# Logit products of two attention heads as 64-row tiles side by side, in a gated cross-attention and expert layer on one core

## The chip, the cores and the metric

The kernel runs on one core of a Trainium2 chip. The metric is device time in microseconds (us) of one execution. The kernel before was timed three times: 414.6, 415.75 and 416.56 us, median 415.75 us.

## The reference

The input `x` is 4 batches of 256 tokens by 256 features. Two gated sublayers follow each other:

```python
x = x + tanh(g_xattn) * attention(layernorm(x), ctx, pos)   # 32 heads of 8, 256 queries x 256 keys per batch
x = x + tanh(g_ffn)   * experts(layernorm(x))               # 64 experts, top 8, capacity 128, inner size 96
...
q = rope(x @ Wq, pos);  k = rope(ctx @ Wk, pos);  v = ctx @ Wv
w = softmax(q @ k.T / sqrt(8));  attn = (w @ v) @ Wout + bout
```

The experts add, for each token, eight weighted results of `down(silu(gate(x)) * up(x))`.

## The kernel before

**Stages.** A prologue loads inputs and prepares batch 0 (to about 29 us). Then come 32 attention *steps*, 8 per batch (groups `g` 0 to 7 of four heads each), and three tail steps, to about 228 us. Then the last residual, the last routing, and from about 273 us a loop over 64 experts, and at the end a sum of the terms (to 413 us). Steps are numbered here 0 to 31 through all batches, so that step 9 is batch 1, group 1. The middle two batches run from a hardware loop (`regions`), with the same code for both.

**How a head is put into a matmul.** To keep float32 accuracy in bfloat16 products, queries and keys are split into bfloat16 parts, and each head takes `PARTS` = 64 of them (six parts of 8, two rows for the subtracted maximum, and padding). So 128 partitions hold two heads. `t1` (L531) transposes the split queries and keys of four heads into `psT1`, a bank of 1024 bfloat16 columns: the first 512 are queries, the last 512 keys. ScalarE evacuates it in `evac_qk` (L744) by three copies: queries to `qT`, and keys twice 64 partitions to `kT`, each head's keys at its own 256 columns; the other 64 partitions of these columns stay zero from a memset on GpSimd (L1267). With these zeros one matmul of 128 rows and 512 columns gives the logits of both heads.

**A step.** In step `g`, TensorE (`step`, L595) works on four groups at once. In this order it

1. waits for `qk_ready`, transposes the next group (`t1`, 8 transposes), and makes `logits` 0 and 1 of this group (one per tile of 128 queries, into `psS[0]` and `psS[1]`);
2. transposes the queries of the group before again, now with its maxima in them (`t2`), and does a side job (`do`: projections and transposes of the next batch, or output projection and routing of the batch before);
3. `logits` 2, `shifted` 0, `logits` 3, `shifted` 1, where `shifted` makes transposed logits with the maximum subtracted, of the group two before, two matmuls of 256 columns per head into `psST`;
4. a side job, then `pv` (16 matmuls in column tiles of 32, of the group three before), `shifted` 2 and 3, `ot` (two transposes of what `pv` gave), and a third side job.

`need` makes each `logits` wait for the maximum two before it (`max_done`), each `shifted` for the exponential two before it (`exp_done`), and `ot` for ScalarE's copy of `psO` (`evac_ot`, L764).

VectorE (L1122) takes the four maxima (`row_max`, L951), copies `qm` (L979; in some groups ScalarE does, L762), writes the maxima into the split queries (`store_max`, L961 and L964), normalises (`norm`, L971 and L973), and does the side work written out in `BESIDE` between them: the split of the next queries (`split_q`, L932 to L944), the residual and layer norm, the choice of experts, the places. ScalarE (L798) does `evac_qk`, the copy for the first side job, `expo` 0 and 1, `evac_ot`, `expo` 2 and 3 (L757), the last copy. Every engine works strictly in the order of its program.

GpSimd (L1341) rotates queries and keys of the next batch (`rotate`, `turn`, L361 to L367), and after the routing of a batch writes its rows into `slots` by 16 indirect DMAs (`scatter`, L1327). In the two middle batches, the rotation of the next queries comes behind the 16 DMAs of the batch before, and `split_q` part 0 in group 3 waits for it. In the last batch, the root of the last layer norm (`root`, L1299) comes behind 13 of the 16 DMAs.

Of the kernel before, what the change touches and what calls it, by code (L numbers as in the profile page):

```python
# [23 lines left out]
P = 128  # L24
F32 = mybir.dt.float32
BF16 = mybir.dt.bfloat16
U32 = mybir.dt.uint32
I32 = mybir.dt.int32
ALU = mybir.AluOpType
ACT = mybir.ActivationFunctionType  # L30
AX = mybir.AxisListType

PARTS = 64
PROD = 48
MAXROWS = 50
# [42 lines left out]
def flamingo(nc, x, ctx_1024, fside_BxSx2_0, g_xattn, g_ffn, L0_xattn_Wq, L0_xattn_Wkv, L0_xattn_Wout,  # L78
             L0_xattn_bout, L0_ffn_router_weight, L0_ffn_gate_up_proj, L0_ffn_down_proj, out):
    B, N, D = x.shape  # L80
# [34 lines left out]
    with ExitStack() as ctx:  # L115
# [34 lines left out]
        qT = sb("qT", [P, 4, 2 * N], BF16)  # L150
        kT = sb("kT", [P, 4, 2, 2 * N], BF16)
# [216 lines left out]

        def parts_of(buf, b):

            size = TB * H * PARTS
            return buf[:, bass.ds((b % 2) * size, size)].rearrange("p (n r d) -> p n r d", r=PARTS // HD, d=HD)
# [98 lines left out]
        def _(pe):  # L471
# [73 lines left out]
            def logits(b, g, j):  # L545

                t, ct = j % 2, j // 2
                need(pe, max_done, b * H + 4 * g + j - 1)
                pe.matmul(psS[t][:], qT[:, g % 4, ct * N + t * P:ct * N + (t + 1) * P], kT[:, g % 4, ct, :],  # L549
                          start=True, stop=True).then_inc(s_full, 1)  # L550
# [11 lines left out]
            def shifted(b, g, j):  # L562

                h, ct = j % 2, j // 2
                if j == 0:
                    pe.wait_ge(qm_ready, b * G + g + 1)
                need(pe, exp_done, b * H + 4 * g + j - 1)
                for kc in range(TB):
                    last = pe.matmul(psST[h][:, kc * N:(kc + 1) * N],  # L569
                                     kT[:, g % 4, ct, h * N + kc * P:h * N + (kc + 1) * P],  # L570
                                     qm[:, g % 2, ct * N:(ct + 1) * N], start=True, stop=True)
                last.then_inc(st_full, 1)
# [22 lines left out]
            def step(region, b, g):  # L595
# [3 lines left out]
                if new:  # L599
                    pe.wait_ge(qk_ready, b * G + g + 1)  # L600
                    if g < G - 1:
                        t1(b, g + 1, b % 2)
                    elif region != "last":
                        t1(b + 1, 0, (b + 1) % 2)
                    logits(b, g, 0)
                    logits(b, g, 1)
# [6 lines left out]
                if new:  # L613
                    logits(b, g, 2)
                if two:
                    shifted(*two, 0)
                if new:
                    logits(b, g, 3)
                if two:
                    shifted(*two, 1)  # L620
# [4 lines left out]
                if two:  # L625
                    shifted(*two, 2)
                    shifted(*two, 3)
# [90 lines left out]
        def _(act):  # L718
# [25 lines left out]
            def evac_qk(n, slot):  # L744
                act.wait_ge(t1_full, n + 1)
                act.copy(qT[:, slot, :], psT1[:, 0:2 * N])  # L746
                for h in range(2):
                    last = act.copy(kT[64 * h:64 * h + 64, slot, :, h * N:(h + 1) * N],  # L748
                                    psT1[64 * h:64 * h + 64, 2 * N:4 * N].rearrange("p (c n) -> p c n", c=2))
                last.then_inc(qk_ready, 1)  # L750

            def expo(b, g, j):
# [4 lines left out]
                act.activation(probs[:, g % 2, j * 2 * N:(j + 1) * 2 * N], psST[j % 2][:], ACT.Exp,  # L757
# [129 lines left out]
        def _(dve):  # L887
# [58 lines left out]
            def row_max(b, g, j):  # L946
# [3 lines left out]
                t, ct = j % 2, j // 2  # L950
                dve.tensor_reduce(nmax[:, g % 2, t, 2 * ct:2 * ct + 2], psS[t][:].rearrange("p (h k) -> p h k", h=2), AX.X, ALU.max,  # L951
# [277 lines left out]
        def _(pool):  # L1229
# [36 lines left out]
            pool.memset(k16[:, :, PROD:MAXROWS], 1.0)  # L1266
            pool.memset(kT[:].bitcast(F32), 0.0).then_inc(pads, 1)  # L1267
# [126 lines left out]
```

## Time and profile before

| | |
|---|---|
| median of three runs | 415.75 us |
| the profiled execution | 414.76 us, its span 412.8 us |
| PE busy | 283.6 us (69%), 2110 matmuls |
| DVE busy | 259.3 us (63%) |
| ACT busy | 220.9 us (53%) |
| POOL busy | 194.7 us (47%) |

The span is from the first to the last instruction; 1.96 us of the execution lie around it. PE is TensorE's matmuls, PEld its weight loads, DVE VectorE, ACT ScalarE and POOL GpSimd. The shares are means over stages that differ, and matmul ends are modelled, so that a matmul in a dense row is busy for longer than the distance from it to the next.

### The profile page before, as it was taken

What the parts mean: (1) busy time and instruction counts of PE and PEld (TensorE: products, weight loads), DVE (VectorE), ACT (ScalarE), POOL (GpSimd) and SP (SyncE); (2) the same over time, 40 slices, a digit from 0 to 9 for tenths busy, and PEclk for the clock granted to TensorE, in tenths of its full rate; (3) what the DMA queues carried; (4) which work ended last, traced back from release to release, by engine and by line L of the source; (5) the groups of instructions that cost most, each with busy time, mean ns of one, the idle gap of its engine ahead of it and who ended that gap; (6) DMA issues with size and microseconds to landing.
All of it is one profiled execution on the core that took longest, in us unless ns stands there. A gap on an engine that the chain in (4) does not pass through costs nothing. (4 is left out here: it accounts for less than half of the span.)

```text
span 412.8 us, 7897 instructions
## 1 busy us (share of the span) xinstructions
PE 283.6 (69%) x2110; PEld 195.8 (47%) x2110; DVE 259.3 (63%) x664; ACT 220.9 (53%) x485; POOL 194.7 (47%) x218
## 2 busy tenths in 40 slices
PE   3529689998889957889888330059999999960000
PEld 1325334654546534545554220049999999950000
DVE  4459966779687649787774240016656665633997
ACT  2457779895988947989877020004454555540000
POOL 6683711046226793157305756705666666670000
PEclk9999979999999989999999855559999999995555
DMA  7999999500009998024201349679998777437941
GB/s 209 388 400 379 249 217 217 176 2 2 0 2 303 340 344 274 10 76 153 79 2 70 123 163 298 205 233 322 329 398 295 240 225 230 148 105 306 425 159 38
DMA packets 54156, 83.95 MB, mean 203 GB/s; under 512 B 5730, under 2 KB 48075, under 8 KB 53104
## 3 DMA queue, kind: packets, MB, share of 16 engines
q1 hardware_dynamic: 46960, 64.44, 49.5%
q0 software_dynamic: 7168, 19.17, 12.5%
q8 instruction: 13, 0.21, 0.2%
q14 instruction: 15, 0.12, 0.1%
HBM read 42.41 MB, written 42.99 MB: 207 GB/s over the span
## 5 line engine op out<-in xcount | busy, mean ns | idle before, releaser
L951 DVE TENSOR_REDUCE nmax<-psS 128x2 f32<-128x512 f32 x128 | 83.6, 682 | 19.5 <-PE psS L549 19.4
L1363 POOL DMA_INDIRECT terms<-ye,xe x64 | 62.2, 972 | 40.0 <-issue 37.3
L757 ACT ACTIVATE probs<-psST 128x512 f32<-128x512 f32 x128 | 70.7, 599 | 11.2 <-PE psST L569 10.2
L1327 POOL DMA_INDIRECT slots<-rows,idx x48 | 47.4, 987 | 20.6 <-issue 16.1
L549 PE MATMUL psS<-kT,qT 128*128 128x512 bf16 x128 | 45.3, 396 | 13.3 <-DVE nmax L951 13.3
L678 PE MATMUL psST<-wgu,xeT 128*128 (+1 forms) x256 | 54.0, 334 | 0.0
L569 PE MATMUL psST<-qm,kT 128*128 128x256 bf16 x256 | 45.7, 281 | 1.4 <-ACT probs L757 1.1
L671 PE MATMUL psS<-identf,xe 128*128 128x128 f32 x128 | 25.8, 285 | 28.2 <-DMA xe<-slots 28.2
L1188 DVE COPY xeT<-psS 128x256 f32<-128x256 f32 x64 | 27.2, 424 | 28.6 <-PE psS L671 26.1
L861 ACT ACTIVATE sg<-psST 128x96 f32<-128x96 f32 x64 | 16.1, 251 | 53.8 <-PE psST L678 53.8
L867 ACT ACTIVATE ye<-psT,xe 128x256 f32<-128x256 f32 x64 | 30.4, 475 | 22.0 <-PE psT L690 21.6
L678 PEld LDWEIGHTS psST<-wgu,xeT 128*128 128x128 f32 x256 | 41.7, 197 | 0.4 <-DVE xeT L1188 0.4
L671 PEld LDWEIGHTS psS<-identf,xe 128*128 128x128 f32 x128 | 24.8, 196 | 31.7 <-issue 28.3
L690 PE MATMUL psT<-wd,hT 96*128 (+1 forms) x128 | 38.2, 381 | 0.0
L1193 DVE TENSOR_TENSOR hsb<-psST,sg 128x96 f32<-128x96 f32 x64 | 16.5, 258 | 34.5 <-ACT sg L861 34.5
L748 ACT COPY kT<-psT 64x512 bf16<-64x512 bf16 x64 | 37.2, 582 | 0.4
L582 PE MATMUL psO<-probs,vaug 128*32 128x256 f32 x512 | 36.0, 400 | 0.7 <-ACT probs L757 0.7
L1221 DVE TENSOR_REDUCE total<-fin 128x256 f32<-128x2048 f32 x8 | 28.7, 3586 | 10.6 <-DMA fin<-terms 10.6
L569 PEld LDWEIGHTS psST<-qm,kT 128*128 128x128 bf16 x256 | 22.3, 99 | 25.6 <-ACT probs L757 12.7
L549 PEld LDWEIGHTS psS<-kT,qT 128*128 128x128 bf16 x128 | 11.5, 98 | 26.3 <-DVE nmax L951 25.4
L746 ACT COPY qT<-psT 128x512 bf16<-128x512 bf16 x32 | 19.0, 593 | 8.1 <-PE psT L541 7.9
L541 PE MATMUL psT<-identb,qsp 128*128 128x128 bf16 x128 | 14.2, 228 | 10.2 <-DVE qsp L944 7.6
(165 smaller groups left out, 495.2 us busy)
## 6 DMA issues: line engine op xcount, KB each, us to landing
slots<-zrow SPq DMA_DIRECT2D x1, 12288.0 KB, 37.6
xe<-slots SPq DMA_DIRECT2D x64, 192.0 KB, 3.6
wgu<-in_L_ffn_gate_up_proj SPq DMA_DIRECT2D x24, 384.0 KB, 6.1
terms<-zrow SPq DMA_DIRECT2D x8, 1024.0 KB
fin<-terms SPq DMA_DIRECT2D x8, 1024.0 KB, 11.8
wd<-in_L_ffn_down_proj SPq DMA_DIRECT2D x4, 1536.0 KB, 24.0
wgu<-in_L_ffn_gate_up_proj SPq DMA_DIRECT2D x2, 1536.0 KB, 13.6
terms<-ye,xe POOLq DMA_INDIRECT x64, 3.4
```

The costliest lines, as they stand in the source:

```text
L549: pe.matmul(psS[t][:], qT[:, g % 4, ct * N + t * P:ct * N + (t + 1) * P], kT[:, g % 4, ct, :], start=True, stop=True).then_inc(s_full, 1)
L569: last = pe.matmul(psST[h][:, kc * N:(kc + 1) * N], kT[:, g % 4, ct, h * N + kc * P:h * N + (kc + 1) * P], qm[:, g % 2, ct * N:(ct + 1) * ...
L582: last = pe.matmul(psO[32 * j:32 * j + 32, 0:N], vaug[:, kc, (4 * g + j) * VCOLS:(4 * g + j + 1) * VCOLS], probs[:, g % 2, (2 * j + kc) * ...
L671: last = pe.transpose(bank_xT[par][:, c * C:(c + 1) * C], xe[:, r, c:D:DC], identf[:])
L678: last = pe.matmul(bank_gu[par][:, 0:I2], xeT[:, par, c * C:(c + 1) * C], wgu[:, e, c * I2:(c + 1) * I2], start=(c == 0), stop=(c == DC - 1))
L690: pe.matmul(bank_y[par][:, 0:D], hT[0:I, par, :], wd[0:I, e, :], start=True, stop=True).then_inc(y_full, 1)
L748: last = act.copy(kT[64 * h:64 * h + 64, slot, :, h * N:(h + 1) * N], psT1[64 * h:64 * h + 64, 2 * N:4 * N].rearrange("p (c n) -> p c n", ...
L757: act.activation(probs[:, g % 2, j * 2 * N:(j + 1) * 2 * N], psST[j % 2][:], ACT.Exp, scale=SCALE).then_inc(exp_done, 1)
L867: act.activation(ye[:, r % YES, :], bank_y[r % 2][:, 0:D], ACT.Copy, scale=xe[:, r, bass.ds(D + e, 1)]).then_inc(ye_ready, 1)
L951: dve.tensor_reduce(nmax[:, g % 2, t, 2 * ct:2 * ct + 2], psS[t][:].rearrange("p (h k) -> p h k", h=2), AX.X, ALU.max, negate=True).then_i ...
L1327: pool.indirect_dma_start(out=slots, out_offset=bass.IndirectOffsetOnAxis(ap=idx[:, t, k:k + 1], axis=0), in_=there[:, t, :], in_offset=No ...
L1363: pool.indirect_dma_start(out=terms, out_offset=bass.IndirectOffsetOnAxis(ap=xe[:, e % RING, ID + e:ID + e + 1].bitcast(U32), axis=0), in_ ...
```

## The change

Queries and keys now share one tile `qk` with the layout of `psT1`, so that `evac_qk` is a single copy of 1024 columns. The zeros beside the keys, and their memset, are gone. A matmul now takes the 64 partitions of one head alone: `logits` makes two matmuls of 256 columns per head (one per tile of queries), the bank `psS[h]` now belongs to a head and no longer to a tile of queries. `shifted` takes 64 partitions too. Matmuls of the two halves alternate: head 0 and head 1 of the same product in `both_heads`, or `logits` of one head with `shifted` of the other in `logits_beside`. Both waits of such a pair stand ahead of its first matmul. In order that the two halves differ in `logits_beside`, `shifted` and `expo` take head 1 first. The amount of VectorE work is the same.

```diff
-        qT = sb("qT", [P, 4, 2 * N], BF16)
-        kT = sb("kT", [P, 4, 2, 2 * N], BF16)
+        qk = sb("qk", [P, 4, 2 * 2 * N], BF16)
+        qT, kT = qk[:, :, 0:2 * N], qk[:, :, 2 * N:4 * N]
...
+            def wait_logits(b, g, j):
                 need(pe, max_done, b * H + 4 * g + j - 1)
-                pe.matmul(psS[t][:], qT[:, g % 4, ct * N + t * P:ct * N + (t + 1) * P], kT[:, g % 4, ct, :],
-                          start=True, stop=True).then_inc(s_full, 1)
+            def logits(b, g, j, t):
+                h, ct = j % 2, j // 2
+                ins = pe.matmul(psS[h][:, t * N:(t + 1) * N], qT[rows_of_head(h), g % 4, ct * N + t * P:ct * N + (t + 1) * P],
+                                kT[rows_of_head(h), g % 4, ct * N:(ct + 1) * N], start=True, stop=True)
+                if t == TB - 1:
+                    ins.then_inc(s_full, 1)
...
+            def shifted(b, g, j, kc):
+                h, ct = other_head(j), j // 2
+                ins = pe.matmul(psST[h][:, kc * N:(kc + 1) * N],
+                                kT[rows_of_head(h), g % 4, ct * N + kc * P:ct * N + (kc + 1) * P],
+                                qm[rows_of_head(h), g % 2, ct * N:(ct + 1) * N], start=True, stop=True)
+                if kc == TB - 1:
+                    ins.then_inc(st_full, 1)
+            def both_heads(make, wait, at, j):
+                wait(*at, j)
+                wait(*at, j + 1)
+                for part in range(TB):
+                    make(*at, j, part)
+                    make(*at, j + 1, part)
+            def logits_beside(new, j, old, i):
+                if new:
+                    wait_logits(*new, j)
+                if old:
+                    wait_shifted(*old, i)
+                for part in range(TB):
+                    if new:
+                        logits(*new, j, part)
+                    if old:
+                        shifted(*old, i, part)
...
-                    logits(b, g, 0)
-                    logits(b, g, 1)
+                    both_heads(logits, wait_logits, (b, g), 0)
...
-                if new:
-                    logits(b, g, 2)
-                if two:
-                    shifted(*two, 0)
-                if new:
-                    logits(b, g, 3)
-                if two:
-                    shifted(*two, 1)
+                here = (b, g) if new else None
+                logits_beside(here, 2, two, 0)
+                logits_beside(here, 3, two, 1)
...
-                    shifted(*two, 2)
-                    shifted(*two, 3)
+                    both_heads(shifted, wait_shifted, two, 2)
...
-                act.copy(qT[:, slot, :], psT1[:, 0:2 * N])
-                for h in range(2):
-                    last = act.copy(kT[64 * h:64 * h + 64, slot, :, h * N:(h + 1) * N],
-                                    psT1[64 * h:64 * h + 64, 2 * N:4 * N].rearrange("p (c n) -> p c n", c=2))
-                last.then_inc(qk_ready, 1)
+                act.copy(qk[:, slot, :], psT1[:]).then_inc(qk_ready, 1)
...
-            pool.memset(kT[:].bitcast(F32), 0.0).then_inc(pads, 1)
```

## Rows read from the trace of the kernel before

**Rows 1.** Windows by stage: length; PE, PEld, DVE, ACT, POOL busy; clock; DMA share; GB/s.

```profile
29.00:124.00 95.00, 82.47 (x670) 46.58 (x670) 75.42 (x175) 76.56 (x156) 30.18 (x29) 0.95 0.56 144
124.00:150.00 26.00, 23.71 (x199) 14.08 (x198) 14.64 (x36) 21.37 (x44) 19.98 (x20) 1.00 0.99 328
150.00:221.00 71.00, 60.30 (x560) 34.93 (x560) 58.38 (x171) 56.61 (x117) 29.15 (x33) 0.98 0.32 110
```

**Rows 2.** Group of the maxima: busy us, mean ns of one, idle before, releaser.

```profile
L951 DVE TENSOR_REDUCE nmax<-psS 128x2 f32<-128x512 f32 x128 | 83.6, 682 | 19.5 <-PE psS L549 19.4
```

**Rows 3.** Timeline of step 26: start us, us, instruction, and idle before it.

```profile
187.18 0.39 PE L541 MATMUL psT<-identb,qsp 128*128 128x128 bf16 x4
...
187.63 0.59 PE L549 MATMUL psS<-kT,qT 128*128 128x512 bf16 x2
187.83 0.59 ACT L746 COPY qT<-psT 128x512 bf16<-128x512 bf16 x1
...
188.04 1.29 DVE L951 TENSOR_REDUCE nmax<-psS 128x2 f32<-128x512 f32 x2 [0.20 <-PE psS L549]
...
188.31 1.17 ACT L748 COPY kT<-psT 64x512 bf16<-64x512 bf16 x2
...
189.39 0.39 PE L549 MATMUL psS<-kT,qT 128*128 128x512 bf16 x1
189.40 0.32 PEld L569 LDWEIGHTS psST<-qm,kT 128*128 128x128 bf16 x2
189.50 1.13 ACT L757 ACTIVATE probs<-psST 128x512 f32<-128x512 f32 x2
...
189.62 0.38 PE L569 MATMUL psST<-qm,kT 128*128 128x256 bf16 x2
...
189.93 1.07 PE L582 MATMUL psO<-probs,vaug 128*32 128x256 f32 x16
...
190.93 0.61 PE L569 MATMUL psST<-qm,kT 128*128 128x256 bf16 x4
191.07 0.37 ACT L766 COPY otsb<-psO 128x256 f32<-128x256 f32 x1 [0.43 <-PE psO L582]
...
191.49 0.44 PE L592 MATMUL psO<-identf,otsb 128*128 128x128 f32 x2
...
191.77 0.39 PE L541 MATMUL psT<-identb,qsp 128*128 128x128 bf16 x4
```

**Rows 4.** Groups by line: ScalarE copies of 1024 and 512 columns.

```profile
L776 ACT CAST ksp<-ksb 128x1024 bf16<-128x1024 f32 (+1 forms) x4 | 4.2, 1047 | 0.0
...
L777 ACT CAST ksp<-ksb 128x512 bf16<-128x512 f32 (+1 forms) x4 | 2.5, 628 | 0.0
```

**Rows 5.** Timeline ahead of step 0, behind the evacuation of the first keys.

```profile
29.19 0.58 PE L541 MATMUL psT<-identb,qsp 128*128 128x128 bf16 x4 [2.00 <-ACT kT L748]
```

**Rows 6.** Timeline of step 5, where TensorE waits for the exponentials.

```profile
60.67 1.09 ACT L757 ACTIVATE probs<-psST 128x512 f32<-128x512 f32 x2
...
61.33 0.88 PE L569 MATMUL psST<-qm,kT 128*128 128x256 bf16 x4 [0.77 <-ACT probs L757]
```

**Rows 7.** Timeline of step 9, TensorE and the side job `q`.

```profile
79.34 1.12 PE L494 MATMUL psX<-wq,xT 128*128 128x256 f32 x4
...
80.30 0.38 PE L549 MATMUL psS<-kT,qT 128*128 128x512 bf16 x1
```

**Rows 8.** Window of step 12 at the lower clock (one of three such stretches).

```profile
101.00:104.50 3.50, 3.50 (x27) 1.92 (x26) 2.61 (x10) 1.89 (x4) 0.00 (x0) 0.52 0.02 5
```

**Rows 9.** Timeline of step 12, `pv` at the lower clock.

```profile
101.09 1.92 PE L582 MATMUL psO<-probs,vaug 128*32 128x256 f32 x16
```

**Rows 10.** Timeline of GpSimd and VectorE: first of 16 scatters, and who waits behind.

```profile
125.13 1.24 POOL L1327 DMA_INDIRECT slots<-rows,idx  x1 [2.54 <-issue]
...
150.05 0.23 DVE L932 COPY qsp<-zeros 128x128 bf16 x1 [5.41 <-POOL qsb L367]
```

**Rows 11.** Timeline of VectorE after the last step.

```profile
238.23 0.73 DVE L1013 TENSOR_SCALAR rows_last<-xall,mv,rstd 128x256 f32<-128x256 f32 x2 [4.28 <-POOL rstd L1299]
```

More of the change, by code:

```diff
@@ L367, in turn, with other_head @@
             eng.tensor_tensor(buf[:], one, other, ALU.add).then_inc(done, 1)
+        def other_head(j):
+            return 1 - j % 2
         def parts_of(buf, b):
@@ L543, in t1, with rows_of_head @@
                 last.then_inc(t1_full, 1)
-            def logits(b, g, j):
-                t, ct = j % 2, j // 2
+            def rows_of_head(h):
+                return slice(PARTS * h, PARTS * h + PARTS)
+            def wait_logits(b, g, j):
                 need(pe, max_done, b * H + 4 * g + j - 1)
-                pe.matmul(psS[t][:], qT[:, g % 4, ct * N + t * P:ct * N + (t + 1) * P], kT[:, g % 4, ct, :],
-                          start=True, stop=True).then_inc(s_full, 1)
+            def logits(b, g, j, t):
[4 more added lines that the diff above has]
+                    ins.then_inc(s_full, 1)
             def t2(b, g, par):
@@ L560, in t2, with wait_shifted @@
                 last.then_inc(t2_full, 1)
-            def shifted(b, g, j):
-                h, ct = j % 2, j // 2
+            def wait_shifted(b, g, j):
                 if j == 0:
@@ L567, in shifted @@
                 need(pe, exp_done, b * H + 4 * g + j - 1)
[L568 to L572, printed above, removed]
+            def shifted(b, g, j, kc):
[21 more added lines that the diff above has]
+                        shifted(*old, i, part)
             def pv(b, g):
@@ L756, in expo @@
                     need(act, pv_done, b * G + g - 1)
-                act.activation(probs[:, g % 2, j * 2 * N:(j + 1) * 2 * N], psST[j % 2][:], ACT.Exp,
+                h = other_head(j)
+                n = 2 * (j // 2) + h
+                act.activation(probs[:, g % 2, n * 2 * N:(n + 1) * 2 * N], psST[h][:], ACT.Exp,
                                scale=SCALE).then_inc(exp_done, 1)
@@ L949, in row_max @@
                     need(dve, m_ready, b * G + g - 1)
-                t, ct = j % 2, j // 2
-                dve.tensor_reduce(nmax[:, g % 2, t, 2 * ct:2 * ct + 2], psS[t][:].rearrange("p (h k) -> p h k", h=2), AX.X, ALU.max,
+                h, ct = j % 2, j // 2
+                dve.tensor_reduce(nmax[:, g % 2, :, 2 * ct + h], psS[h][:].rearrange("p (t k) -> p t k", t=TB), AX.X, ALU.max,
                                   negate=True).then_inc(max_done, 1)
@@ L1265, in _ @@
             pool.memset(k16[:, :, MAXROWS:PARTS].bitcast(F32), 0.0)
-            pool.memset(k16[:, :, PROD:MAXROWS], 1.0)
-            pool.memset(kT[:].bitcast(F32), 0.0).then_inc(pads, 1)
+            pool.memset(k16[:, :, PROD:MAXROWS], 1.0).then_inc(pads, 1)
             pool.wait_ge(sin_done, 1)
```

## The prediction, made before the changed kernel ran

> **What bounds the kernel now.** I read the page of the profile first (the busy share of each engine), then windows by stage, the groups by line, and the timeline of single steps. The whole span is 412.8 us, and the change touches only the attention steps. From step 0 to the routing of batch 1 (29 to 124 us) DVE is busy for 75.4 of 95 us, ACT for 76.6, PE for 82.5; from 150 to 221 us it is 58.4, 56.6 and 60.3 of 71 us [rows 1]. No engine is full, so the step is a chain that runs through several of them, and what a shorter instruction is worth depends on whether it stands on that chain.
>
> The chain is read in a step with few side jobs, step 26, from one `t1` to the next (4.59 us) [rows 3]: `t1` to the first logits 0.45 (eight transposes, 0.056 apart); to the first maximum 0.41; two maxima and the start of `logits` 3, 1.35; to `shifted` 1, 0.23; to `pv` 0.31; `pv` to `shifted` 2, 1.00; to `ot` 0.56, because `ot` waits for ACT's copy, which waits for `pv`; to the next `t1` 0.28. The sum is 4.59. So VectorE's two maxima, 0.68 each [rows 2], and TensorE take turns. `evac_qk` runs beside them: it ends at 189.48, the exponentials run to 190.6, and `pv` still holds TensorE until 190.9 [rows 3]. ACT is a bound only where other copies make `evac_qk` late: in step 5 `shifted` 2 waits 0.77 us for the first exponential [rows 6], and step 6 follows suit.
>
> Two stretches take no gain at all. GpSimd writes the rows of batch 1 with 16 DMAs from 125.13, 1.28 us apart, and only then rotates the next queries; VectorE waits 5.41 us for them, to 150.05 [rows 10]. From the routing of batch 1 (124.0) to 150.05 the time is GpSimd's. And after the last step VectorE waits 4.28 us for `root`, which stands behind 13 such DMAs [rows 11]; so the end is counted from the routing of batch 3, at 221 us, and the tail steps don't count. What lies behind it (experts, sums) keeps its length.
>
> **The change part by part.**
>
> *The copy.* Three copies take 1.65 us from 187.83 to 189.48 [rows 3]. The new one has 1024 columns. The trace has no PSUM copy that long; the copies from SBUF go from 0.628 to 1.047 for 512 more columns, 0.42 [rows 4], and 0.59 + 0.42 is 1.01. Gain 0.64 us of ACT per step, of which counts: the first keys, for which TensorE does wait (2.00 us idle) [rows 5]: -0.64. Step 5: the second exponential ends at 61.76 [rows 6] and would end at 61.12, so both `shifted`, ACT's copy and `ot` come 0.6 earlier. Step 6 has `evac_qk` late by a cast of 1.05; I find -0.34 there before `pv` binds. Together -1.6. In the other steps the cover is `pv` and the maxima; without it each would give up to 0.64.
>
> *Two halves at once.* The trace has no matmul of 64 rows. The nearest rows are the column tiles of `pv`: matmuls of 256 columns in the full array follow each other at (0.61 - 0.38)/2 = 0.115, and one is busy for 0.38 - 0.11 = 0.27; the 16 matmuls of `pv`, as long and in float32, are busy for 1.07 us in all, less than 16 times 0.115 [rows 3]. So tiles of one mode do run at once. Four halves in two pairs then need 0.22 where `logits` and `shifted` needed 0.22 + 0.22; one after the other they need 0.44. I take the pairs, as the column tiles are the nearest row. The signal for the first maximum now comes from the third matmul, 0.11 + 0.27 after the first, as late as the end of the 512 columns before (0.38): no gain there. What remains on the chain of step 26 is `logits` 3 with `shifted` 1: -0.22. `logits` 2 with `shifted` 0 is hidden by the second maximum, `shifted` 2 and 3 by ACT's copy of `psO`.
>
> *The switch of tiling.* From `shifted` 1 to `pv` 189.62 + 0.22 = 189.84 becomes 189.93: 0.1 us, while `t1` to `logits` shows no gap [rows 3]. The step had two such borders, `pv` in and out, and they stay. New ones: `t1` to `logits` 0 (on the chain, +0.1), `logits` 1 to `t2` (hidden by the wait for the maximum, unless a side job fills it), into `logits` 2 after a side job, and `shifted` to `ot` (hidden behind the copy). I take 0.1 each, some 25 of them on the chain. Bounds: nothing below, since the first weights may load before the array is empty, and 0.27 above, the busy time of a whole matmul, by which the sum below would be 25 times 0.17 less good, +0.9.
>
> The Trainium skill (TensorEngine Tiling (Array Packing), Key Properties) states that a change of the tiling mode drains TensorE, which speaks against a step with seven borders in place of two. The rows at `pv` show 0.1 of it; drained to the modelled end of the last matmul, each border would cost 0.27 - 0.11 = 0.16, and the sum below would be -1.9 in place of -3.4.
>
> *The waits.* `shifted` 2 now waits for the second exponential as well. In step 26 that ends about 190.6, before `pv` is out; in step 5 the shorter copy pays for it (counted). `logits` 0 now waits for the last maximum of the step before; only step 1 is late by it, 0.1. The waits of `logits_beside` were passed before in the same order. What is queued behind them is TensorE's own `t2` and `pv`, whose readers are ACT and VectorE. VectorE's maxima read as many columns as before: 0.
>
> *The memset.* GpSimd ran it long ahead of the first use, in idle time behind which it waits for the sines: 0. DMAs and queues of SP are not touched.
>
> **The sum**, step by step. To the routing of batch 1: first copy -0.64; steps 5 and 6 -0.94; clean steps 2, 7, 8, 10, 14: -0.22 + 0.10 = -0.12 each, -0.60. Step 9 has job `q` ahead of `logits` 2 (79.34, logits at 80.30 [rows 7]), and TensorE is the chain throughout: three pairs -0.66, three borders +0.3, so -0.36 (`q_a` leaves no idle to hide in). Steps 4 and 12 fall to the lower clock, where `pv` takes 1.92 for 1.07 [rows 9]; columns take twice as long, and two pairs instead of one count: -0.5 and -0.4. Steps 1, 3, 11, 13 pay for borders and have VectorE's side work behind them: +0.29 +0.07 +0.07 +0.10 = +0.53. Steps 0 and 15 are VectorE's: 0. Together -2.9. Steps 16 to 19: 0 (GpSimd). From 150 us: step 20 -0.3; 22, 24, 25, 26 at -0.12, -0.48; 21, 28, 29 +0.1 each; 23, 27, 30, 31 nothing, VectorE has no gap in them. Together -0.5. In all -3.4 us. The profiled execution (414.76, of it 412.8 span and 1.96 around it) would be 411.4; it lies 1.0 under the median, so the median goes from 415.75 to 412.4 us, 0.8% faster. About 0.5%, 2.1 us, is what a measurement of this kernel can tell from no change.
>
> **The rivals.**
>
> *The halves don't overlap* (slower). A weight load of a half must then wait for the half's own matmul. For it: there are 16 loads a step for `logits` and `shifted` in the place of 12, all in pairs, and no 64-row pair is in the trace. Against it: a load of L569 lies inside the matmul before it in the same rows, 189.40 in 189.39 to 189.78 [rows 3]. Then no pair gains (each gives back 0.22) and the first maximum comes 0.11 later. The 9 clean steps change from -0.12 to +0.2, +2.9 in all; step 9 +0.66; the three cold steps +1.4; the others +1.0. That is -3.4 + 6.0 = +2.6: 418.3 us. It decides as soon as a pair takes over 0.35 instead of 0.22. The Trainium skill (TensorE: Matmul & The Clock Gate, Part 3) states that a weight load overlaps matmuls in flight only where the row group differs. By that rule the second pair would wait for its weights, and this rival would hold; the row above speaks against it.
>
> *The lower clock spreads.* The clock has fallen three times in the steps, each time after a stretch in which TensorE mostly waited; one such stretch has PE at 0.52 [rows 8] and costs about 1.4 us (`pv` 0.85 of it [rows 9], the rest in `shifted`, `ot`, `t1`). The change takes 0.86 us of streaming out of each step and so makes TensorE idler. Five more such stretches make +7.0 - 3.4 = +3.6: 419.4 us. Against it: in step 13, where it also waited long, the clock stayed up.
>
> *The gain is swallowed.* VectorE or GpSimd bound more steps than I counted: only the first copy, step 5 and the cold steps remain, -1.6: 414.2 us, no change by the measure.
>
> *Borders are free, and more.* Some 25 borders on the chain at 0.1 come back: -5.9: 409.9 us. For it: weights of one half may load while the other runs.
>
> **Chances.** The forecast 0.46, borders free 0.12, swallowed 0.17, no overlap 0.15, lower clock 0.10. Faster by over 0.5%: 0.42 of the first and 0.11 of the second, 0.53. Slower: 0.11 of no overlap and 0.07 of the clock, 0.18. The rest, 0.29, lies within 0.5%. Range 409.0 to 418.5: from free borders to no overlap; the forecast's own is 410.5 to 414.
>
> **What the profile will show.** Right: L951 still 0.68 and as many; one copy of 1.0 us per step instead of three; 256 matmuls of logits, starting in twos within some ns, pairs 0.11 apart; 0.1 between `t1` and logits; `pv` 0.2 sooner after `logits` 3; the GpSimd wait of VectorE in step 19 grown from 5.41 to about 6; the routing of batch 1 at 121.1 in place of 124.0, of batch 3 at 217.6 in place of 221. Wrong: halves 0.11 apart (no overlap), more than three stretches at the lower clock, or VectorE idle no less in clean steps.

## The result, and the profile after

The kernel got slower. The median of 20 runs is 417.73 us (414.87 to 420.98), beside 414.88 us for 20 runs of the kernel before (413.60 to 416.56); the ratio is 1.0064, with an interval of 1.0047 to 1.0082. The forecast was 412.4 us and faster, with 0.18 on slower. The time lies in the range (409.0 to 418.5), the forecast and its sign don't hold. The profiled execution took 418.99 us with a span of 417.2, in place of 414.76 and 412.8; it is one of the slower of its 20, so that the two traces lie 4.4 us apart and the medians 2.85.

The page of the profile after: busy time by engine, the granted clock in 40 slices, and the groups that answer to [rows 2, 3] (L978 was L951, L560 was L549, L584 was L569, L775 the three copies of L746 and L748).

```profile
PE 273.6 (66%) x2238; PEld 182.3 (44%) x2238; DVE 258.3 (62%) x664; ACT 202.2 (48%) x421; POOL 192.3 (46%) x217
...
PEclk9999989999779986899999955559999999995555
...
L978 DVE TENSOR_REDUCE nmax<-psS 128x2 f32<-128x512 f32 x128 | 83.8, 685 | 24.2 <-PE psS L560 23.9
...
L560 PE MATMUL psS<-qk 64*128 64x256 bf16 x256 | 38.4, 289 | 20.3 <-DVE nmax L978 20.0
...
L584 PE MATMUL psST<-qm,qk 64*128 64x256 bf16 x256 | 38.2, 289 | 3.0 <-ACT probs L784 2.9
...
L775 ACT COPY qk<-psT 128x1024 bf16<-128x1024 bf16 x32 | 32.5, 1017 | 9.7 <-PE psT L545 9.5
```

Every edit did what it says: ScalarE has 18.7 us less to do, one copy takes 1.017 us (forecast 1.01), the maxima take what they took (0.685 and 0.682). Yet VectorE waits 24.2 us for the logits, not 19.5.

**The step itself is as forecast.** The timeline of step 26 in the profile after, instructions in the order of their starts:

```profile
191.19 0.39 PE L545 MATMUL psT<-identb,qsp 128*128 128x128 bf16 x4
...
191.73 0.39 PE L560 MATMUL psS<-qk 64*128 64x256 bf16 x4
...
192.91 0.09 PEld L584 LDWEIGHTS psST<-qm,qk 64*128 64x128 bf16 x1
192.91 0.28 PE L560 MATMUL psS<-qk 64*128 64x256 bf16 x1 [0.45 <-DVE nmax L978]
192.91 0.28 PE L584 MATMUL psST<-qm,qk 64*128 64x256 bf16 x1
192.92 0.10 PEld L560 LDWEIGHTS psS<-qk 64*128 64x128 bf16 x1
...
193.03 0.27 PE L560 MATMUL psS<-qk 64*128 64x256 bf16 x1
193.03 0.27 PE L584 MATMUL psST<-qm,qk 64*128 64x256 bf16 x1
...
193.50 0.28 PE L560 MATMUL psS<-qk 64*128 64x256 bf16 x1 [0.20 <-DVE nmax L978]
...
193.83 1.07 PE L618 MATMUL psO<-probs,vaug 128*32 128x256 f32 x16
...
195.67 0.39 PE L545 MATMUL psT<-identb,qsp 128*128 128x128 bf16 x4
```

The two halves start together, the next pair 0.12 later. The transposes to the first logits take 0.54 where they took 0.45 [rows 3]: the border of tiling, +0.1. From `logits` 3 (193.50) to `pv` (193.83) it is 0.33 where it was 0.54: -0.21. From `t1` to `t1` the step takes 4.48 us for 4.59, so -0.11; the forecast had -0.12.

**Where the time went.** Windows by stretch: length; PE, PEld, DVE, ACT, POOL busy; granted clock; DMA share; GB/s. First the kernel before:

```profile
50.00:56.80 6.80, 5.23 (x30) 2.33 (x31) 4.22 (x8) 2.29 (x5) 1.40 (x1) 0.50 1.12 217
101.20:104.60 3.40, 3.40 (x26) 1.90 (x25) 2.51 (x9) 1.98 (x5) 0.00 (x0) 0.51 0.02 5
152.40:155.80 3.40, 2.77 (x10) 1.93 (x11) 3.37 (x6) 0.59 (x1) 3.25 (x4) 0.51 1.04 342
...
109.30:119.50 10.20, 9.30 (x94) 5.73 (x93) 7.13 (x27) 8.99 (x21) 1.61 (x2) 1.00 0.01 2
```

and the kernel after:

```profile
54.70:58.10 3.40, 3.40 (x30) 1.32 (x27) 1.45 (x4) 1.50 (x4) 0.00 (x0) 0.54 1.11 221
109.30:119.50 10.20, 9.77 (x69) 5.29 (x66) 5.24 (x22) 5.96 (x11) 1.15 (x1) 0.51 0.00 1
153.70:163.90 10.20, 8.27 (x54) 4.11 (x54) 8.59 (x21) 4.44 (x8) 5.91 (x5) 0.51 0.81 260
167.30:170.70 3.40, 3.40 (x27) 1.43 (x25) 0.99 (x4) 1.58 (x4) 0.00 (x0) 0.53 0.00 0
```

A clock of 0.5 is the 1.2 GHz level, 1.0 the level of 2.4 GHz. The windows at the lower level add up to 13.6 us of the steps in the kernel before and to 27.2 in the kernel after, which has four such stretches for three. In the same window, 109.3 to 119.5 us, TensorE gets through 69 matmuls and VectorE through 22 instructions, for 94 and 27 before: the same chain at half the clock.

The start holds a further stretch. The clock record says nothing ahead of its first event, and the page fills that with 1.00; the durations tell the level. The same transposes and the same job `q` of step 1, before:

```profile
33.37 0.39 PE L541 MATMUL psT<-identb,qsp 128*128 128x128 bf16 x4
...
34.68 1.08 PE L494 MATMUL psX<-wq,xT 128*128 128x256 f32 x4
```

and after:

```profile
33.72 0.63 PE L545 MATMUL psT<-identb,qsp 128*128 128x128 bf16 x4
...
35.66 1.93 PE L498 MATMUL psX<-wq,xT 128*128 128x256 f32 x4
```

By the clock record the clock rises at 32.9 us before and only at 37.4 after. So the loss sits in three places, by the first maximum of each step in both traces: steps 0 to 2, +2.0 us; steps 13 to 16, +2.5; steps 20 to 22, +2.5. Between them, from step 2 to 13, the kernel after gains 2.7 us, and the terms of the forecast for those steps make 2.5. That the two agree is luck: in these steps the kernel before is at the lower level for 10.2 us (50.0 to 56.8, 101.2 to 104.6) and the kernel after for 3.4, and with the clock held (below) the same steps gain 1.4.

### The profile page after: what moved, and what is told of

The parts are those of the page before. It is cut to its first block and busy times, and to the rows that moved or that the text cites. A ratio compares the mean times of both kernels' runs of the same rounds, so it can differ in the third digit from the quotient of the medians.

```text
span 417.2 us, 8162 instructions
## 1 busy us (share of the span) xinstructions
PE 273.6 (66%) x2238; PEld 182.3 (44%) x2238; DVE 258.3 (62%) x664; ACT 202.2 (48%) x421; POOL 192.3 (46%) x217
## 5 line engine op out<-in xcount | busy, mean ns | idle before, releaser
L978 DVE TENSOR_REDUCE nmax<-psS 128x2 f32<-128x512 f32 x128 | 83.8, 685 | 24.2 <-PE psS L560 23.9
L560 PE MATMUL psS<-qk 64*128 64x256 bf16 x256 | 38.4, 289 | 20.3 <-DVE nmax L978 20.0
L1215 DVE COPY xeT<-psS 128x256 f32<-128x256 f32 x64 | 27.2, 424 | 28.5 <-PE psS L700 26.2
L584 PE MATMUL psST<-qm,qk 64*128 64x256 bf16 x256 | 38.2, 289 | 3.0 <-ACT probs L784 2.9
L618 PE MATMUL psO<-probs,vaug 128*32 128x256 f32 x512 | 38.0, 418 | 0.7 <-ACT probs L784 0.7
L775 ACT COPY qk<-psT 128x1024 bf16<-128x1024 bf16 x32 | 32.5, 1017 | 9.7 <-PE psT L545 9.5
L560 PEld LDWEIGHTS psS<-qk 64*128 64x128 bf16 x256 | 11.2, 95 | 41.1 <-DVE nmax L978 34.1
L719 PEld LDWEIGHTS psT<-wd,hT 96*128 96x128 f32 x128 | 19.3, 191 | 2.5 <-DVE hT L1225 0.2
L618 PEld LDWEIGHTS psO<-probs,vaug 128*32 128x32 f32 x512 | 14.1, 115 | 14.2 <-issue 6.1
```

The costliest lines, as they stand in the source:

```text
L560: ins = pe.matmul(psS[h][:, t * N:(t + 1) * N], qT[rows_of_head(h), g % 4, ct * N + t * P:ct * N + (t + 1) * P], kT[rows_of_head(h), g % 4 ...
L584: ins = pe.matmul(psST[h][:, kc * N:(kc + 1) * N], kT[rows_of_head(h), g % 4, ct * N + kc * P:ct * N + (kc + 1) * P], qm[rows_of_head(h), ...
L618: last = pe.matmul(psO[32 * j:32 * j + 32, 0:N], vaug[:, kc, (4 * g + j) * VCOLS:(4 * g + j + 1) * VCOLS], probs[:, g % 2, (2 * j + kc) * ...
L719: pe.matmul(bank_y[par][:, 0:D], hT[0:I, par, :], wd[0:I, e, :], start=True, stop=True).then_inc(y_full, 1)
L775: act.copy(qk[:, slot, :], psT1[:]).then_inc(qk_ready, 1)
L978: dve.tensor_reduce(nmax[:, g % 2, :, 2 * ct + h], psS[h][:].rearrange("p (t k) -> p t k", t=TB), AX.X, ALU.max, negate=True).then_inc(max ...
```

## The experiments

Each kernel ran beside the kernel before on the same chip. Kernels that ran together (the first four below; the four of the unrolling; `after_uf2` to its three copies; the last four) are compared by their medians, the others by their ratios to the kernel before, whose medians were 415.26, 416.28, 415.72 and 414.95 us. "Unread matmuls" are products of an identity with itself, put where TensorE idles, into a bank that the next real matmul overwrites.

### Does the clock cost what the change should give?

```diff
+            def fill(bank, n):
+                for _ in range(n):
+                    pe.matmul(bank, identb[:], identb[:].unsqueeze(1).to_broadcast([P, 4, P]), start=True, stop=True)
...
+                            fill(psT2[:, :].bitcast(F32), 4 if g == 4 else 1)     # ahead of each t2
...
+            fill(psS[0][:], 14)                                                   # prologue
```

> The changed kernel with idle time of TensorE filled: 14 matmuls of 128x512 bfloat16 ahead of the first queries, one ahead of each t2 (four in group 4), and four ahead of the transposes of ynT in group 5; their results are overwritten unread. Clock theory (the change's own steps gain some 3 us, and what was lost are stretches at the lower clock: 32.9 to 37.4, 109 to 119, 153 to 164 and 167 to 170 us): the stretches at the lower clock within 29 to 221 us shrink to two or fewer, and the time falls by 5 to 9 us from the changed kernel, to 409 to 413 us. Rival (borders between tiling modes and joint waits cost it): no better than the changed kernel, about 418 us, or worse by the added matmuls.

> The same added matmuls in the kernel before. Clock theory: it has three such stretches of 3.4 to 6.8 us to lose, so 1 to 4 us faster than before, and 2.5 to 4 us slower than the changed kernel with the same filling, which is what the change is worth at one clock. Rival: equal to before or slower, and the filled changed kernel is slower than this one by the 2.9 us that separate the unfilled ones.

The changed kernel with them takes 415.57 us (ratio 0.9995, interval 0.9979 to 1.0011), the kernel before 415.82 (1.0014, 0.9997 to 1.0031). So matmuls that nobody reads make the changed kernel 0.7% faster, and do nothing for the kernel before. Both effects are smaller than was expected, and so is the difference between the two filled kernels (0.25 us for 2.5 to 4). The clock says why: in its steps the filled kernel before still has 13.6 us at the lower level (51.4 to 58.2, 150.4 to 157.2), as many as unfilled, and the filled changed one has as many too, in place of 27.2. The stretch of step 13 to 15 is gone (the filled changed kernel, its window):

```profile
109.00:119.60 10.60, 9.05 (x104) 4.98 (x103) 7.79 (x28) 9.04 (x20) 1.61 (x2) 1.00 0.01 2
```

From step 13 to 16 this kernel takes 0.6 us less than the kernel before, where the changed kernel takes 2.5 more. The stretch from 167.1 is gone as well. The others stayed (to 38.4, 55.4 to 58.8, 151.0 to 161.2), so the change wasn't yet measured at one clock.

```diff
-                pe.matmul(psS[t][:], qT[...], kT[:, g % 4, ct, :],
+                pe.matmul(psS[t][:, 0:N], qT[...], kT[:, g % 4, ct, 0:N],
...
-                    last = pe.matmul(psST[h][:, kc * N:(kc + 1) * N], ..., qm[:, g % 2, ct * N:(ct + 1) * N],
+                    last = pe.matmul(psST[h][:, kc * N:kc * N + P], ..., qm[:, g % 2, ct * N:ct * N + P],
...
+            for bank in (*psS, *psST):
+                pe.matmul(bank[:], identb[:], identb[:].unsqueeze(1).to_broadcast([P, 4, P]), start=True, stop=True)
```

The last two lines write the four banks once in the prologue, so that the columns left out hold something.

> The kernel before with half the columns in each logits matmul (256) and each shifted matmul (128), the other halves of the banks left as they were, so half of the logits are left out. It takes from TensorE as many columns as the change does by running two halves at once, but with full-array matmuls, no new border and no new wait. Clock theory: TensorE is idler, so the lower clock spreads as in the changed kernel: more than three stretches or longer ones, and the time is no better than before, 415 to 419 us. Rival (the 64-row tiles themselves, or their borders, cost the time): the clock stays as before and the time is 2 to 5 us under before, 410 to 413 us.

413.31 us (0.9965, 0.9938 to 0.9991). The clock did what was expected: the low stretches in the steps double, from 13.6 to 27.3 us, though the tiling is that of before. Making TensorE idler is enough to spread them. The time missed: it is 1.95 us under the kernel before, where 415 to 419 was expected. Shorter matmuls gave back more than the clock took, so that low stretches alone don't decide the sign.

```diff
-                act.copy(qk[:, slot, :], psT1[:]).then_inc(qk_ready, 1)
+                act.copy(qT[:, slot, :], psT1[:, 0:2 * N])
+                for h in range(2):
+                    last = act.copy(kT[64 * h:64 * h + 64, slot, :], psT1[64 * h:64 * h + 64, 2 * N:4 * N])
+                last.then_inc(qk_ready, 1)
```

> The changed kernel with the evacuation put back to three copies (queries, and twice 64 partitions of keys) into the new layout; the matmuls stay changed. Prediction's own account: the single copy is worth 1.6 us (first keys, steps 5 and 6), so this is 1 to 2 us slower than the changed kernel, some 419 us. Rival: the copy hides everywhere but at the first keys: 0.4 us or less; or the longer copy gives the clock another phase, and the difference is of either sign and larger than 2 us.

421.47 us (1.0146, 1.0110 to 1.0181), 0.8% above the changed kernel. The single copy seems to be worth more than its 1.6 us in the forecast, but the low stretches in the steps grew here too, from 27.3 to 34.1 us.

### Holding the clock

The places for unread matmuls differ between batches, and the middle two come from one hardware loop. So the loop was unrolled first:

```diff
-            with eng.Fori(1, B - 1) as b:
+            for b in range(1, B - 1):
```

> The kernel before with the loop over the two middle batches written out (a control for the next two; no register in its operands). t1 at the border of batches takes 1.05 us with registers and 0.61 without, so some 0.5 us per batch less: 1 to 2 us under before, stretches at the lower clock as in before.

> The changed kernel with the same loop written out, a control. Clock theory: still more time at the lower clock than the unrolled kernel before, and 2 to 5 us slower than it. Rival: slower than it by the borders alone, with as much time at the lower clock.

> The unrolled kernel before with matmuls whose results are overwritten unread, put where TensorE idles, by step: 32 in the prologue and 6 behind the first t1, one ahead of most t2, 5, 3 and 26 ahead of t2 in group 4 of batches 0, 1 and 2, some ahead of logits 2 and 3 in group 4 of batches 0 and 1, and 5, 5 and 3 ahead of ynT. Clock theory: no stretch at the lower clock from 29 to 221 us, or one; 2 to 5 us under its control.

> The same matmuls in the unrolled changed kernel. Clock theory: with the clock held, the change gives what the prediction counted, 2.5 to 4 us under the kernel before with the same filling, and 6 to 10 us under its own control; about 407 to 410 us. Rival (borders, joint waits): it stays level with or above the filled kernel before even where both clocks are high.

Unrolled, the kernel before takes 409.45 us, the changed one 411.24; with unread matmuls put by batch and group 406.25 and 405.81. The unrolling alone took off 6.8 us where 1 to 2 were expected. The unread matmuls give the kernel before 3.2 us and the changed one 5.4; the difference between the two, 0.44 us, is again smaller than the 2.5 to 4 that were expected. The clock of the first now stays up through all steps, but the changed one still has one low stretch in step 1, by which that step takes 5.00 us in place of 3.53. Five more unread matmuls in step 0 were tried against it, in both. The whole placement with them:

```diff
+PRO, AHEAD = 32, 6                                    # prologue; ahead of step 0
+AT_T2 = {(0, 4): 5, (1, 4): 3, (2, 4): 26}            # else 1, none in groups 1, 3, 4
+AT_Y = {1: 5, 2: 5, 3: 3}
+BESIDE_L = {(0, 0, 3): 1, (0, 4, 2): 7, (0, 4, 3): 4, (1, 4, 2): 3, (1, 4, 3): 2}
...
+                    fill(psX[:], 4 if region == "first" else 0)
```

> The unrolled, filled changed kernel with five more such matmuls in step 0 (one ahead of logits 3, four ahead of the transposes of xnT, where TensorE waits for VectorE). In the version without them the clock fell from 33.8 to 37.2 us and step 1 took 5.0 us in place of 3.5. Clock theory: that stretch goes, steps 1 to 3 keep up with the filled kernel before, and 1.5 to 2.5 us are gained, to some 403.5 us. Rival (something of the change itself makes steps 0 to 2 long, such as the wait for the last maximum ahead of logits 0): still 5 us for step 1, 405.8 us.

> The same five matmuls in the unrolled, filled kernel before, whose clock was high already. Clock theory: no change against the 406.25 us without them (within 0.3 us), and 2.5 to 3.5 us above the changed kernel with the same filling: the worth of the change at one clock as the prediction counted it. Rival: less than 1 us between the two.

Changed: 404.33 us (0.9730, 0.9709 to 0.9751); before: 406.38 (0.9780, 0.9758 to 0.9803). Windows over all steps, first the filled kernel before, then the filled changed one:

```profile
20.00:222.00 202.00, 185.44 (x1591) 105.33 (x1613) 151.99 (x397) 162.94 (x335) 94.07 (x103) 1.00 0.57 172
```

```profile
20.00:220.00 200.00, 171.51 (x1739) 88.09 (x1737) 152.83 (x397) 144.87 (x271) 94.19 (x102) 1.00 0.57 174
```

At one clock through all steps, the change makes the kernel 2.05 us faster, a little less than was expected (2.5 to 3.5). What it is worth against the same kernel without it, with the time at the lower level that it adds from 29 us to the last maximum of step 31, in one profiled execution of each (the durations tell the level ahead of the first event):

| both kernels | changed less unchanged, us | lower level, changed less unchanged, us |
|---|---|---|
| as they are | +2.85 | 35.7 - 17.5 = 18.2 |
| unrolled | +1.79 | 28.0 - 18.8 = 9.2 |
| with some unread matmuls, loop kept | -0.25 | 23.0 - 19.0 = 4.0 |
| unrolled, with more of them | -0.44 | 3.4 - 0 = 3.4 |
| the same, step 1 at the higher clock too | -2.05 | 0 - 0 = 0 |

The less time at the lower level the change adds, the more it is worth.

### What each part is worth at the held clock

```diff
-                for part in range(TB):
-                    make(*at, j, part)
-                    make(*at, j + 1, part)
+                for head in range(2):
+                    for part in range(TB):
+                        make(*at, j + head, part)
```

> The filled changed kernel with the matmuls of a pair in another order: both of one head, then both of the other, so that of four only the middle two can run at once. Borders, copy and waits stay. By the prediction's terms pv comes 0.11 us later behind logits 3 in each step where that is on the chain, some 16 of them: 1 to 2 us slower than the paired one. Rival (TensorE's share of the chain is covered by VectorE's maxima once the clock is high): 0.5 us or less.

> The filled changed kernel with the evacuation in three copies. With the clock held, the copy is worth what the prediction gave it: 0.64 us at the first keys and 0.94 in steps 5 and 6, so 1 to 2 us slower than with one copy. Rival: the 3.7 us between the unfilled versions (421.5 and 417.7) are the copy's own, and it is 3 us or more slower here too.

Without pairs (in `logits_beside` too) 404.81 us (0.9746), 0.5 more, and a span of 402.3, 0.5 less: pairing is worth nothing that shows, as the rival said. With three copies 408.72 us (0.9847, 0.9823 to 0.9871): the single copy is worth 4.4 us, or 3.4 by the spans, again as the rival said and not the 1 to 2 expected. That is more than the whole change, so with the 64-row matmuls alone it is slower than the filled kernel before, by 2.3 us.

One suspect was the joint wait of `shifted` 2 and 3:

```diff
-                    both_heads(shifted, wait_shifted, two, 2)
+                    for i in (2, 3):
+                        wait_shifted(*two, i)
+                        for part in range(TB):
+                            shifted(*two, i, part)
```

> The filled changed kernel (one copy) with shifted 2 and 3 made one after the other again, each behind its own wait. Theory (the joint wait puts ScalarE on the chain only where its copies are long): with one copy little is left to gain, within 0.7 us of the 404.33 us. Rival (joint wait costs by itself): 1 us or more under it.

> The same with the evacuation in three copies. Theory: the joint wait and three copies together cost the 4.4 us, so this falls from 408.7 to 405.5 to 407 us. Rival (the copies, or the borders, cost it without the wait): it stays at 408 us or more.

With the single copy 404.33 us: the joint wait costs nothing. With three copies 407.80 us: by the ratios to the kernel before (0.9831 and 0.9847) this is 0.7 us less, within the intervals, by the spans (404.5 and 406.2) 1.7. So the joint wait explains a part at most, less than was expected.

Last, the single copy under the matmuls of before, at 128 rows. The keys of both heads then share columns, so the logits of the two heads are summed, and the exponential's scale is set to 1e-6: the attention weights are left out.

```diff
-                pe.matmul(psS[t][:], qT[...], kT[:, g % 4, ct, :],
+                pe.matmul(psS[t][:], qT[...], kT[:, g % 4, :],
...
+                act.copy(qk[:, slot, :], psT1[:]).then_inc(qk_ready, 1)
...
-                               scale=SCALE).then_inc(exp_done, 1)
+                               scale=1e-6).then_inc(exp_done, 1)
```

> The filled kernel before, full-array matmuls and separate waits, with the single copy of 1024 columns. The keys of both heads then stand in the same columns with no zeros, and the exponential has a scale of 0.000001, so the attention weights are left out; as many matmuls, columns and copies as otherwise. The prediction's account of the copy: 1.6 us under the 406.38 us. Rival: the 4.4 us that the copy is worth in the changed kernel, so 402 us.

403.90 us (0.9734), span 401.4: no slower than the changed kernel with its clock held (404.33 us, 402.8), nor than that with separate waits, which ran beside it (404.33 us, 402.5). So at one clock the whole gain is the copy's, within what these medians tell. By its first maxima against the filled kernel before, it gains 0.63 us ahead of step 0, 0.75 from step 5 to 6, 0.22 to step 7; these are the three places of the forecast (0.64, 0.60, 0.34). And it gains 0.5 from step 15 to 16, 0.5 from 23 to 24, and 0.5 in three smaller pieces between steps 11 and 22, of which the forecast had nothing. Step 15 in the filled kernel before:

```profile
113.92 1.17 ACT L773 COPY kT<-psT 64x512 bf16<-64x512 bf16 x2
...
114.96 1.07 PE L601 MATMUL psO<-probs,vaug 128*32 128x256 f32 x16
115.12 0.58 ACT L787 COPY qm<-psT 128x512 bf16<-128x512 bf16 x1
...
115.60 1.09 ACT L782 ACTIVATE probs<-psST 128x512 f32<-128x512 f32 x2
...
116.26 0.88 PE L588 MATMUL psST<-qm,kT 128*128 128x256 bf16 x4 [0.23 <-ACT probs L782]
```

and with the single copy:

```profile
112.35 0.59 ACT L783 COPY qm<-psT 128x512 bf16<-128x512 bf16 x1
...
112.83 1.10 ACT L778 ACTIVATE probs<-psST 128x512 f32<-128x512 f32 x2
...
112.96 1.07 PE L601 MATMUL psO<-probs,vaug 128*32 128x256 f32 x16
...
113.96 0.61 PE L588 MATMUL psST<-qm,qk 128*128 128x256 bf16 x4
```

In this group ScalarE copies `qm` as well. Behind three copies it comes so late that the first exponential starts 0.64 us after `pv`, and `shifted` 2 waits for it, 1.30 us after `pv`. Behind one copy the exponential starts ahead of `pv`, and `shifted` 2 follows `pv` directly, after 1.00.

The best version was taken one step further, with 24 float32 matmuls ahead of the expert loop:

> The filled changed kernel with 24 float32 matmuls of 128x512 between the last routing and the expert loop, where TensorE idles for 28 us. The loop's first 4 us ran at the lower clock (two steps of gate and up in 1.65 and 1.29 us in place of 0.82 and 0.65); held high they give 1.5 to 2.5 us: 402 to 403 us.

404.63 us (0.9756): no gain, where 1.5 to 2.5 us were expected. The clock was high from 240.2 us, and fell at 264.0, just behind the start of the loop (first window ahead of it, second in it):

```profile
240.50:264.00 23.50, 19.52 (x48) 8.49 (x46) 0.03 (x1) 0.00 (x0) 14.51 (x15) 1.00 0.66 221
264.30:267.50 3.20, 3.20 (x12) 2.74 (x11) 1.17 (x4) 0.25 (x1) 0.00 (x0) 0.51 0.94 313
```

The loop's first matmul shows what came between:

```profile
263.45 1.24 PE L727 MATMUL psS<-identf,xe 128*128 128x128 f32 x4 [3.92 <-DMA xe<-slots]
```

The added matmuls were done at 259.5, and TensorE then waited 3.92 us for the first rows. So this run doesn't test a clock held up to the loop: for that the matmuls would have to go on until the rows are there.

The kernel that beats both is thus the changed one, unrolled and filled: 404.33 us, 2.7% under the kernel before.

## Why the prediction was wrong, step by step

**The step that failed is the sum.** It added terms that were all priced at the clock of the trace before, as if that clock stood however idle the change made TensorE. A second step failed beside it: the terms of the 64-row matmuls, -1.8 of the -3.4 us, brought nothing even at the held clock (see the borders below).

The forecast had the first of these as a rival, "the lower clock spreads", with five more stretches like the one of [rows 8], a price of 1.4 us each, and a time of 419.4 us. The traces show 13.6 us more at the lower level in the steps, about four times the window of [rows 8], and the later rise at the start. Against the -2.05 us of the change at a held clock, the +2.85 of the medians leaves 4.9 us for what the clock took, and the +4.4 of the two profiled spans 6.4 (an estimate, as the held kernels are unrolled and these are not); the rival had 7.0. So it named the cause, and its sign of being wrong, more than three stretches, came; its chance of 0.10 was too low. What was held against it ("in step 13, where it also waited long, the clock stayed up") was one place where the kernel before kept the level: there the changed kernel lost it, for 10.2 us. That this is the cause is shown, and not only a coincidence: unread matmuls take the stretch of steps 13 to 15 away and its loss with it, and with the clock held in all steps the sign turns.

**The copy, forecast -1.6 us:** measured -1.9 by the ratios and -3.1 by the spans under 128-row matmuls, and -4.4 (-3.4) under 64-row ones. The three terms were right together, 1.60 for 1.58. Left out were groups in which ScalarE is as full as in step 5, because it copies `qm` too. In step 15, which the forecast gave to VectorE, the cover of `pv` isn't there, and by the size of its gain not in step 23.

**Two halves at once, 0.22 for a pair of products:** right; pairs start 0.12 apart, the halves together. The Trainium skill (TensorE: Matmul & The Clock Gate, Part 3) lets a weight load overlap running matmuls only where the row group differs. The trace shows otherwise: the load of L560 at 192.92 lies inside the matmul of L560 in the same rows, 192.91 to 193.19. So the rival "no overlap" fell, as the row of `pv` had said.

**The borders, 0.1 each:** right in step 26 (0.09 there), so the array is not drained to the modelled end of its last matmul, which would have taken 0.16. So in a clean step pairs and borders leave -0.11, for a forecast of -0.12. But over all steps the 64-row matmuls bring nothing: at the held clock the kernel with 128-row matmuls and one copy is not slower. Of the forecast's -1.8 for them, 0.9 was for steps 4 and 12 at the lower clock, which has no place when the clock is held. The rest is gained in clean steps and lost in a few others. Two of them are steps 13 and 21, where the filled changed kernel loses 0.6 us each against the filled kernel before, for a forecast of 0.1 each. In step 13 of the filled changed kernel:

```profile
100.63 1.16 POOL L1305 TENSOR_TENSOR rt<-ksb,ksp 128x512 f32<-128x512 f32 x1 [0.29 <-ACT ksp L829]
100.64 1.30 DVE L1065 TENSOR_SCALAR rows<-xall,mv,rstd 128x256 f32<-128x256 f32 x1
...
102.91 0.74 PE L523 MATMUL psX<-identf,rows 128*128 128x128 f32 x4 [0.56 <-DVE rows L1065]
```

and of the filled kernel before:

```profile
101.94 0.40 DVE L1038 TENSOR_SCALAR rows<-xall,mv,rstd 128x256 f32<-128x256 f32 x1
102.14 1.22 POOL L1278 TENSOR_TENSOR rt<-ksb,ksp 128x512 f32<-128x512 f32 x1 [0.51 <-ACT ksp L802]
102.86 0.65 DVE L1038 TENSOR_SCALAR rows<-xall,mv,rstd 128x256 f32<-128x256 f32 x1
```

The first of VectorE's two instructions for the normalised rows takes 1.30 us where GpSimd's subtraction starts with it, and ends only behind that (at 101.94, GpSimd's at 101.79); where it starts 0.2 us ahead it takes 0.40. The same two start together in step 21 (152.83, again 1.30 us). In the kernels as they are the two meet in both (1.26 us before, 0.92 after); with the clock held only the changed one runs into it. So "worth nothing" holds for these kernels and not for 64-row matmuls as such: by the first maxima the changed kernel with separate waits loses 0.74 and 0.76 us in these two steps against the 128-row one with a single copy and is only 0.3 behind at step 31, so that without them it might be about 1 us ahead (an estimate). Why VectorE waits for GpSimd is not shown here, and no run moves the two apart.

**VectorE's and GpSimd's shares:** right where GpSimd is the bound. In step 19 VectorE waits longer for the rotated queries than in [rows 10], as forecast (about 6):

```profile
152.07 0.23 DVE L959 COPY qsp<-zeros 128x128 bf16 x1 [6.07 <-POOL qsb L367]
```

The 0.5 us that steps 16 to 19 gained lie inside this wait, and the loss of steps 13 to 16 is passed on by it whole: GpSimd's first scatter starts at 127.06 in place of 125.13, VectorE goes on at 152.07 in place of 150.05 [rows 10]. So the routing of batch 1 is over 1.9 us later and not 2.9 earlier.

**At the held clock** the whole is -2.05 us where the sum had -3.4. The copy gave more than its term, so the 64-row matmuls fall short by more than this difference. By the first maxima against the filled kernel before, steps 5 to 7, 9 and 10 gain what was forecast (1.5 us for 1.5). The losses are those of steps 13 and 21 above, 0.7 us in steps 0 to 2 (forecast: 0.2), which wasn't followed, and 0.6 in step 8, where the fourth matmul of `shifted` 2 and 3 comes 1.10 us after the first, behind an idle that the trace puts down to no other engine:

```profile
72.55 0.39 PE L603 MATMUL psST<-qm,qk 64*128 64x256 bf16 x3
...
73.65 0.27 PE L603 MATMUL psST<-qm,qk 64*128 64x256 bf16 x1 [0.71 <-issue]
```

With separate waits step 8 has no such idle and loses nothing.

**What stays open.** Why the level falls at one wait and stands at another of like length isn't settled by these runs. The part of the three copies' price that is left when the waits are apart (3.5 us by the medians, 2.0 by the spans) was not followed further. The 20 runs of the changed kernel spread over 6.1 us, the five of the held one over 1.2 (403.74 to 404.93). Run by run the granted clock goes along with this in part: the four fastest of the 20 (414.87 to 416.24 us) have the highest mean clock (0.871 to 0.875), the two slowest (420.42 and 420.98) the lowest (0.836 and 0.832), and between them there is no order (0.864 at 418.99, 0.839 at 417.31).

## What to carry to other kernels

Where a profile shows TensorE between its two clock levels, price any work taken off it twice: once at the level of the trace, and once with the level lost in the stretches where it waits most already, and give the second a real chance. Hold the level first (unread matmuls in idle places, as small a number as does it, from the prologue on), and only then measure what a change of the steps is worth. And look in every group, not in one clean step, for what is queued behind a copy: in step 15 the copy that looked covered set the time, because its engine had one more job. Look also at what will run beside an instruction once the work is shifted: an unchanged instruction of VectorE took 1.30 us for 0.40.

## What the runs showed that was not expected

- Unrolling the loop over the two middle batches, with the same instructions in the same order, takes 6.8 us off the kernel before (416.28 to 409.45; ratio 0.9834, 0.9811 to 0.9856), and as a single edit it is worth more than the change studied. Its steps have as much time at the lower level as before (13.7 us), so it is not a gain of the clock's. The runs don't split it between the engines.
- Matmuls that nobody reads are worth 3.2 us to the unrolled kernel before and 5.4 us to the changed one.
- A matmul of 64 rows and 256 columns is busy for 0.28 us at the higher level, as long as one of 128 rows; what halving saves is only that another can run beside it.
